# Rows of score maxima: from SBUF into the query stacks without a buffer in DRAM

**Trace summary.** How to read it: one execution, slowest core, us unless ns; L and a number is a source line. 1 busy time by engine, 2 the same in 40 slices (tenths; PEclk the granted TensorE clock), 3 DMA queues, 4 the chain that set the end, 5 groups by cost and what they waited for, 6 DMA issues and landing times. The chain is left out here.

```text
span 1041.5 us, 25169 instructions
## 1 busy us (share of the span) xinstructions
PE 937.9 (90%) x8188; PEld 774.5 (74%) x8188; DVE 683.6 (66%) x1532; ACT 514.4 (49%) x1066; POOL 425.1 (41%) x772
## 2 busy tenths in 40 slices
PE   3568899999999999999999999999998899898883
PEld 3446688887888887888888888888876667666652
DVE  3477657667667567676676677565577777777751
ACT  2235445545545455455354455454455555556451
POOL 6333343434434434434244344345343444444322
PEclk9769899999999999999999999999999999999886
DMA  6445423322332232223222322433255665666600
GB/s 201 102 103 119 89 62 73 74 63 58 69 79 42 61 88 56 61 63 80 61 57 63 86 70 55 86 74 64 63 131 126 139 149 136 144 136 160 144 25 23
DMA packets 82689, 92.10 MB, mean 88 GB/s; under 512 B 7200, under 2 KB 69440, under 8 KB 82624
## 3 DMA queue, kind: packets, MB, share of 16 engines
q1 hardware_dynamic: 82624, 91.28, 38.4%
HBM read 61.09 MB, written 30.15 MB: 88 GB/s over the span
## 5 line engine op out<-in xcount | busy, mean ns | idle before, releaser
L1083 ACT ACTIVATE E<-s2ps 128x512 f32<-128x512 f32 x384 | 214.6, 596 | 179.5 <-PE s2ps L607 144.6
L882 DVE TENSOR_REDUCE nmax<-s1ps 128x2 f32<-128x512 f32 x256 | 163.7, 681 | 4.7 <-PE s1ps L584 4.0
L526 PE MATMUL work<-xch,Gh 128*128 128x256 f32 x512 | 153.0, 299 | 2.2 <-DVE rest L935 1.6
L527 PE MATMUL work<-xcl,Gh 128*128 128x256 f32 x512 | 145.1, 283 | 0.0
L528 PE MATMUL work<-xch,Gl 128*128 128x256 f32 x512 | 145.0, 283 | 0.0
L1330 POOL TENSOR_TENSOR hl<-hf,hh 128x256 fp32r<-128x256 f32 x128 | 98.7, 771 | 106.8 <-PE acc L528 56.9
L607 PE MATMUL s2ps<-stack 100*128 100x256 bf16 x768 | 131.6, 281 | 10.8 <-DMA stack<-m_scr 10.8
L986 DVE SCALAR_TENSOR_TENSOR th<-th,work 128x256 f32<-128x256 f32 x128 | 53.9, 421 | 131.3 <-ACT th L1101 129.8
L624 PE MATMUL pvps<-E,vaug 128*32 128x256 f32 x1536 | 113.9, 400 | 9.3 <-ACT E L1083 8.4
L526 PEld LDWEIGHTS work<-xch,Gh 128*128 128x128 f32 x512 | 97.7, 191 | 21.7 <-issue 14.8
L1101 ACT ACTIVATE th<-work 128x256 f32<-128x256 f32 x128 | 48.9, 382 | 101.9 <-PE work L528 101.9
(11 more groups left out here) (136 smaller groups left out, 2238.9 us busy)
## 6 DMA issues: line engine op xcount, KB each, us to landing
stack<-scr SPq DMA_DIRECT2D x64, 384.0 KB, 4.4
stack<-scr SPq DMA_DIRECT2D x64, 256.0 KB, 5.2
scr<-qp SPq DMA_DIRECT2D x64, 192.0 KB, 2.3
scr<-kp SPq DMA_DIRECT2D x64, 192.0 KB, 2.3
stack<-scr SPq DMA_DIRECT2D x64, 128.0 KB, 5.6
X<-xT SPq DMA_DIRECT2D x16, 256.0 KB, 4.3
yT<-crm SPq DMA_DIRECT2D x16, 256.0 KB, 5.3
E<-w_ffn SPq DMA_DIRECT2D x2, 1024.0 KB, 6.0
```

Source lines behind the costliest of these rows:

```text
L526: mm(out, lh, rh, start=first, stop=False, skip_group_check=True)
L527: mm(out, lh, rl, start=False, stop=False, skip_group_check=True)
L882: v.tensor_reduce(nmax[:, g // 4, qh, 2 * (g % 4):2 * (g % 4) + 2], s1ps[u % 2][:, :].rearrange("p (h t) -> p h t", h=2), AX_X, ALU.max, n ...
L1083: a.activation(E[:, u % E_RING, :], s2ps[g % 2 if short else u % 2][:, :], ACT.Exp, scale=SCORE_SCALE).then_inc(exp_done, 2 if short else 1)
```

**Starting point.**

| | before |
|---|---|
| time, median of 3 runs | 1044.79 us (1042.7 to 1046.22) |
| span of the profiled execution | 1041.5 us |
| TensorE matmuls busy | 937.9 us, 90% |
| VectorE busy | 683.6 us, 66% |
| ScalarE busy | 514.4 us, 49% |
| GpSimd busy | 425.1 us, 41% |
| 300 to 500 us (first layer): TensorE busy, granted clock, DMA share | 195.44 us, 1.00, 0.30 |
| 840 to 914 us (second layer): TensorE busy, granted clock, DMA share | 66.61 us, 0.95, 0.64 |
| store of rows, `m_scr<-rows` | 64 transfers of 12 KB |
| load of rows, `stack<-m_scr` | 64 transfers of 12 KB |

**Reference program.**

```python
def layer0(x, t):
    x = x + attention(rmsnorm(x, t, g1w, g1b, b1w, b1b), Wq, Wk, Wv, Wo)
    return x + silu(h @ gate_w.T) * (h @ hid_w.T) @ out_w.T   # h = rmsnorm(x, t, g2..)

def layer1(x, mask, cond):
    scores = einsum('bhsd,bhtd->bhst', q, k) * scale           # q, k, v = x @ W.T
    attn = softmax(where(mask, -inf, scores))
    out = einsum('bhst,bhtd->bhsd', attn, v) @ Wo.T
    return out / rms(out) * rms_scale * (1 + sc) + shift
x = x + layer0(x, cond); x = x + layer1(x, mask, cond)
```

**Modification.** The buffer in DRAM and its semaphore go. Instead of one store and one load, each half's maxima are moved by three transfers from SBUF to SBUF, one for each part: eight partitions of `rows` into one partition of the query stack. The transfers wait for the stack rows to be free and for `rows` to be made; the scores wait for all three, and ScalarE overwrites `rows` once the other half's three have landed.

```diff
-                def rows_out(half_):
-
-                    after(sp, shift_loaded[half_], rows_read[half_])
+                def rows_in(half_):
+
+                    after(sp, s2_full, rows_used[half_])
                     after(sp, *rows_made[half_])
-                    sp.dma_start(m_scr[half_], nT).then_inc(shift_written, 16)
-
-                def rows_in(half_):
-                    after(sp, s2_full, rows_used[half_])
-                    after(sp, shift_written, rows_written[half_])
-                    sp.dma_start(qst[par if half_ else 1 - par][MASKED:ROWS, 8 * half_:8 * half_ + 8, :],
-                                 m_scr[half_].rearrange("(r h) t -> r h t", r=3)).then_inc(shift_loaded[half_], 16)
+                    for r in range(3):
+                        sp.dma_start(qst[par if half_ else 1 - par][MASKED + r:MASKED + r + 1, 8 * half_:8 * half_ + 8, :],
+                                     rows[8 * r:8 * r + 8, :]).then_inc(shift_loaded[half_], 16)
...
-                    rows_out(1)
                     rows_in(1)
...
-                    rows_out(0)
                     rows_in(0)
...
-                    after(pe, shift_loaded[g // 4], 16 * (n + 1))
+                    after(pe, shift_loaded[g // 4], 48 * (n + 1))
...
-                after(act, shift_written, 16 * (2 * st.n(1 - half_) + half_))
+                after(act, shift_loaded[1 - half_], 48 * (st.n(0) + half_))
                 a.copy(nT, bank[0:24, 0:P].bitcast(BF16)).then_inc(free, 1)
```

More of the change, by code:

```diff
@@ L298, in build @@
         scr = [nc.dram_tensor(f"scr{i}", (2, 6 * DH, 8 * T), BF16, kind="Internal").ap() for i in range(2)]
-        m_scr = [nc.dram_tensor(f"m_scr{i}", (24, T), BF16, kind="Internal").ap() for i in range(2)]
         x_loaded = sem("x_loaded")
@@ L341, in build @@
         shift_order, shift_parts = sem("shift_order"), sem("shift_parts")
-        shift_written = sem("shift_written")
         shift_loaded = [sem(f"shift_loaded{i}") for i in range(2)]
@@ L449, in step @@
                 rows_used = [held(UNITS * n_b2), held(UNITS * (n_b2 - 1))]
-                rows_read = [held(16 * n_b1), held(16 * n_b2)]
-                rows_written = [held(16 * (2 * n_b1 + 1)), held(16 * (2 * n_b2 + 2))]
                 rows_made = [None, None]
@@ L457, in step @@
                 result_made = held(st.n(-2 - B) + 1)
-                def rows_out(half_):
-                    after(sp, shift_loaded[half_], rows_read[half_])
-                    after(sp, *rows_made[half_])
-                    sp.dma_start(m_scr[half_], nT).then_inc(shift_written, 16)
                 def rows_in(half_):
                     after(sp, s2_full, rows_used[half_])
-                    after(sp, shift_written, rows_written[half_])
-                    sp.dma_start(qst[par if half_ else 1 - par][MASKED:ROWS, 8 * half_:8 * half_ + 8, :],
-                                 m_scr[half_].rearrange("(r h) t -> r h t", r=3)).then_inc(shift_loaded[half_], 16)
+                    after(sp, *rows_made[half_])
+                    for r in range(3):
+                        sp.dma_start(qst[par if half_ else 1 - par][MASKED + r:MASKED + r + 1, 8 * half_:8 * half_ + 8, :],
+                                     rows[8 * r:8 * r + 8, :]).then_inc(shift_loaded[half_], 16)
                 def load_swap(slot):
```

**Estimate beforehand.** TensorE's second-layer waits for the rows, 17.0 us, bound the gain; 1.0 to 1.6 us net in each of 12 waits gives 12 to 17 us at most, 11 kept after other waits: 1034 us, range 1024 to 1043.

**Outcome.** Faster: a run takes 1.0% less time than it did.

| | before | after |
|---|---|---|
| time, median of 4 runs | 1043.74 us | 1032.08 us (1031.45 to 1034.96) |
| ratio after to before, 95% interval | | 0.9898 [0.9878, 0.9918] |
| span of the profiled execution | 1041.5 us | 1029.8 us |
| start to the first result store | 771.76 us | 771.27 us |
| the eleven steps to the twelfth result store | 206.67 us | 200.20 us |

A forecast was written before the change was run, and what follows sets the result against it.

The forecast's parts named there:

- the second trip through DRAM: Second layer: the rows' load back from DRAM, 1.62 us after a 4.57 us store, goes from each of 12 waits.
- The step that failed: Sync queue, second layer: no longer waiting for the store, it can issue the next stack loads before 854.89 us; counted as nothing.
- The bound of 17.0 us: TensorE in the second layer: 10.8 us in 8 matmul waits plus 6.2 us in 4 weight-load waits, at most.
- the two added issues: Sync queue: three transfers per half need two more issues, estimated at 0.3 us each from three stack loads in 1.28 us.
- The way to a slower end: Eight pieces written into one partition land slowly: 12 waits grow by 1.5 us, 18 us, to 1063 us; slower 0.07.
- The chances: Whole kernel's time against before: faster 0.78, same 0.15, slower 0.07.

**Why the forecast was right in its time and not in its reasons.**

The forecast said that the first layer gives nothing, that the second trip through DRAM goes out of TensorE's waits for the rows, and that 11 us come of it: 1034 us, 1024 to 1043. Measured were 1032.08 us, ratio 0.9898 [0.9878, 0.9918]. Point by point:

- **Where.** The first layer is unchanged: the first result store is issued at 771.76 us before and 771.27 us after.
- **The main cause.** In the second layer two limits held the step at 18.2 to 18.4 us at the same time. One is the trip of half 0's rows through DRAM, for which TensorE stood 10.8 us in 8 pauses, 8.9 us of it in the eleven full steps. The other is the Sync queue, which stood still twice in each step until a store had landed (4.63 and 3.39 us in the step at 850 us) and so came late to the key writes and the stack loads. The change lifts both, and the eleven steps fall from 206.67 to 200.20 us, single ones to 17.4 to 17.5 us. The limit of the queue is shown: with the direct transfers kept and the queue made to stand again behind both halves, steps were 18.1 to 18.3 us and the time 0.9971 [0.9948, 0.9995] of before. The limit of the trip is shown less firmly: with the DRAM buffer kept and the queue freed of the stand behind half 1, steps were 18.0 to 18.5 us too and TensorE stood 9.0 us for half 0 as before, but that kernel also delayed the rows of half 1 and stood 4.1 us for them.
- **The two steps behind these eleven.** They fell from 32.97 to 29.05 us, and the forecast had no term for them. The second went from 16.60 us at a granted clock of 0.79 to 14.84 us at 1.00. That is not the rows' doing: it took 14.84 us at 1.00 too with the rows still going through DRAM and half 1's load moved, and 16.72 to 16.75 us at 0.80 in three kernels with direct transfers. The first went from 16.37 us at 0.90 to 14.21 us at 0.88, and was 15.14 us at 0.89 with the queue standing. These 2.2 us at nearly the same clock may come from the shorter trip; they are single executions, and no run shows it.
- **The clock**, for which the forecast had no term either. Over a whole execution the kernel before was granted 0.943 to 0.963 of the full clock (20 executions, median 0.953), the changed kernel 0.958 to 0.966 (four). At like clocks they are some 8 us apart: 1042.87 against 1034.96 us at 0.958, 1039.33 against 1031.66 us at 0.963 and 0.964. So some 8 of the 11.7 us don't hang on the clock, and the rest goes with it; why the changed kernel was granted more was not tested. Of these 8 us the queue's stands take 4 to 5.5 back (1036.97 us with them, 1031.45 us without, at 0.965; 1036.43 and 1032.49 us at 0.966).
- **The step that failed.** The forecast saw that the Sync queue no longer stands waiting for the store, and counted nothing for it. That was half of the condition: where the queue stands as before, 7 of the 10 parts in a thousand that the change won are gone (0.9971 against 0.9898). The Trainium skill, page "DMA: Bandwidth & Descriptors", section "Two DMAs through the same engine are not ordered", says that the issuing engine has to wait for the first transfer's semaphore before it issues one that depends on it. The kernel before does so, and its trace shows the price: in one step 4.63 and 3.39 us pass between the issue of a store and that of the load which depends on it, and nothing else is issued in between.
- **The bound of 17.0 us counted pauses twice.** It added the waits of the matmuls, 10.8 us, to those of the weight loads, 6.2 us. All four waits of the weight loads belong to pauses that the matmuls' eight hold as well. One of them, in the kernel before:

```profile
949.09 0.11 PEld L607 LDWEIGHTS s2ps<-stack 100*128 100x128 bf16 x2 [1.68 <-DMA stack<-m_scr]
949.10 0.39 PE L607 MATMUL s2ps<-stack 100*128 100x256 bf16 x2 [1.50 <-DMA stack<-m_scr]
```

  The bound was 10.8 us in 8 pauses, of which about 8 us went (2.9 us are left). That 11 us came out all the same is chance: the forecast took too much from the waits, and nothing from the queue, the clock and the two steps behind the eleven.
- **The trip and the two added issues.** The forecast took 1.62 us off a trip, kept the rest because the direct transfers stand behind the same stack loads, and added two issues of 0.3 us each: 1.0 to 1.6 us less. At the place it read, the trip fell from 6.38 to 5.65 us, 0.73 us less. A row's issue took 0.64 us in the median, three 2.05 us. It did not matter: in the eleven steps, where the scores waited for the rows, they started 7.81 to 8.14 us behind the stack loads with three transfers, 7.80 us (one pause) with one, and 7.85 to 7.91 us with two spare transfers ahead of the three, against 8.55 to 10.20 us in the kernel before. With one transfer in place of three the steps were the same and the time 0.9920 [0.9893, 0.9947]. The Trainium skill, page "DMA: Bandwidth & Descriptors", section "Rules for kernel authors", advises to coalesce small transfers. Here the issue time agrees (0.75 against 2.05 us), and the kernel's time shows nothing of it.
- **The way to a slower end**, slow landing in one partition, did not come: the pauses for the rows fell to 2.9 us.
- **The chances.** 0.78 stood on faster. The gain of 1.0% is clear of the noise. By a mark of 2% the kernel would count as the same, and so would the 1034 us of the forecast itself.

What holds the steps at 17.5 us now was not tested. In the five kernels with steps of that length the queue waits in each step for the key parts, which are made from TensorE's projections. It does so too in the kernel with the DRAM buffer kept and half 1's load moved, whose steps are 18.0 to 18.5 us, so that wait alone does not settle it.

**What to carry to other kernels.**

A transfer that depends on another one in the same queue cost twice here: its own trip, and the stand of the queue, which delayed all that was issued behind it. Before you put a price on a shorter trip, follow the issuing queue through a whole step and look for waits in it, and ask which other loop of the step is as long: where two are tied, taking away one alone gives little, and taking away both gives what lies between them and the third. A weight load and its matmul can show one pause twice; add the waits of one of the two. And before you read a gain from two stretches of single executions, compare their granted clocks: a step of 14.84 us took 16.6 to 16.75 us where the clock fell.

**What the runs showed of the hardware that was not expected.**

The time of an issue did not go by the bytes: the store of 24 partitions of 512 bytes to DRAM was issued in 0.31 us, a transfer of 8 such pieces from SBUF into one partition in 0.64 us, and one of 24 pieces from SBUF into three partitions in 0.75 us (medians). What sets it was not tested.

TensorE's clock fell to its lower level, 1.2 GHz, in single steps of either kernel. In the kernel after (window; TensorE busy; granted clock is the third number from the end):

```profile
898.00:900.00 2.00, 1.34 (x17) 0.83 (x9) 1.62 (x4) 1.65 (x4) 1.18 (x2) 1.00 0.67 150
900.00:902.00 2.00, 1.64 (x23) 1.09 (x23) 1.57 (x6) 1.38 (x3) 1.26 (x5) 1.00 1.01 164
902.00:904.00 2.00, 2.00 (x18) 1.71 (x12) 1.19 (x4) 0.60 (x1) 1.45 (x8) 0.51 0.95 209
```

In the two stretches ahead of the fall TensorE was busy 1.34 and 1.64 of 2 us. That step took 18.99 us, 1.45 us more than its neighbours (17.54 and 17.53 us). In the kernel before, a step with such a fall took 18.63 us, between neighbours of 18.34 and 18.36 us: its scores at 874.82 us started without the pause for the rows that its neighbours have, so TensorE, slower there, ran in time in which it waits in the neighbours. In the profiled executions the clock fell in six of the eleven steps before and in three after. In steps without a fall the change is worth 0.8 us (18.33 to 18.38 us against 17.48 to 17.56 us between 846 and 960 us).
